# Two of four attention heads turned by DMA in the tiles of 15 to 5 blocks, and the attention result staged and stored unit by unit

### What does this kernel compute?

```
q, k = rope(x @ Wq.T), rope(x @ Wk.T); v = x @ Wv.T    # 16 heads of 128, 4 KV heads
scores = q @ k.T * 128**-0.5
scores = where(iq >= ik - 128, scores, -inf)           # causal, shifted by 128
attn   = softmax(scores) @ v
x = layernorm(x + attn @ Wo.T)
h = silu(x @ Wgate.T) * (x @ Wup.T)                    # FP4 weights, I = 5632
y = h @ Wdown.T;  y = y / sqrt(mean(y*y) + 1e-6)
x = layernorm(x + y)                                   # x is (4, 4096, 2048)
```

### Which lines change?

Units 36 to 59 (tiles of 15, 13, 11, 9, 7 and 5 blocks) now have their first two heads turned by DMA into the new tiles `Tsm`, and the other two on TensorE, two pairs of blocks to a group. For the two DMA heads an odd number of blocks is filled up to an even one, with the added block masked. Their probabilities stand in `Psml[0]` and `Psml[1]` alone. The products of the DMA heads with V come after those of the TensorE heads of the same unit. `Ost` becomes four tiles of one unit each, each stored on its own two units later.

```diff
--- before.py
+++ after.py
@@ -72,7 +72,18 @@
 CH0 = [0]
 for _r in range(NROW):
     CH0.append(CH0[-1] + U_CH[_r // 4])
-U_GRP = [(U_PAIR[u] + 1) // 2 if u < 32 else U_PAIR[u] for u in range(NU)]
+MIX0, MIX1 = 36, 60
+
+
+def two_turned(u):
+    return u < 32 or MIX0 <= u < MIX1
+
+
+def turned_before(u):
+    return min(u, 32) + max(0, min(u, MIX1) - MIX0)
+
+
+U_GRP = [(U_PAIR[u] + 1) // 2 if two_turned(u) else U_PAIR[u] for u in range(NU)]
 GRP0 = [0]
 for _u in range(NU):
     GRP0.append(GRP0[-1] + U_GRP[_u])
@@ -83,7 +94,7 @@
 def group_pairs(g):
     u = GRP_UNIT[g]
     j = g - GRP0[u]
-    return range(2 * j, min(2 * j + 2, U_PAIR[u])) if u < 32 else range(j, j + 1)
+    return range(2 * j, min(2 * j + 2, U_PAIR[u])) if two_turned(u) else range(j, j + 1)
 
 
 def on_dve(g):
@@ -101,7 +112,7 @@
 
 
 def by_dma(u, hh):
-    return u < 32 and hh < 2
+    return two_turned(u) and hh < 2
 
 
 def row_blocks(s):
@@ -230,7 +241,10 @@
     Qt = [sb(f"Qt{b}", 160 + 4 * b, [128, NH, 128], BF16) for b in range(2)]
     mask = [sb(f"mask{b}", 168 + 0.5 * b, [128, 2, 128], BF16) for b in range(2)]
     PTs = [sb(f"PTs{b}", 176 + 2 * b, [128, 512], F32) for b in range(4)]
-    Ost = [sb(f"Ost{b}", 184 + 4 * b, [128, NH, 128], BF16) for b in range(2)]
+    Ost = [sb(f"Ost{b}", 192 + b, [128, 4, 128], BF16) for b in range(4)]
+    Tsm = [[sb(f"Tsm{b}{hh}", kb + dk * hh, [128, 16, 128], BF16) for hh in range(2)]
+           for b, kb, dk in ((0, 184, 4), (1, 98, 4.25))]
+    Plate = [sb(f"Plate{hh}", 184 + 4 * hh, [128, 2048], BF16) for hh in range(2)]
 
     WO_KB = [116 + 4 * x for x in range(11)] + [20, 24, 28] + [52, 56]
     wo = [sb(f"wo{h}", WO_KB[h], [128, D], BF16) for h in range(NH)]
@@ -306,7 +320,7 @@
     dPT, dPT1, tH1 = sem("dPT"), sem("dPT1"), sem("tH1")
     gLp = sem("gLp")
     gNeg = sem("gNeg")
-    dOs = [sem("dOsA"), sem("dOsB")]
+    dOs = [sem(f"dOs{g}") for g in range(4)]
     tQK, tT, tAV = sem("tQK"), sem("tT"), sem("tAV")
     vS, vM, vRc, vEv = sem("vS"), sem("vM"), sem("vRc"), sem("vEv")
     aE, aEv = sem("aE"), sem("aEv")
@@ -359,9 +373,11 @@
         return (Sbig if s < 128 else Ssml)[s % 2]
 
     def P_row(s):
+        u, hh = divmod(s, 4)
+        if u > MIX1 and u % 2 and hh < 2:
+            return Plate[hh]
         if s >= 128:
-            return Psml[s % 8]
-        u, hh = divmod(s, 4)
+            return Psml[hh if by_dma(u, hh) else s % 8]
         return (Pd, Pbig[0], Pbig[3 * (u % 2) + 1], Pbig[3 * (u % 2) + 2])[hh]
 
 
@@ -400,7 +416,7 @@
         def group_box(g):
 
             u, js = GRP_UNIT[g], group_pairs(g)
-            return pair_rows(u, js[0]), (256 if u < 32 else 512) * len(js)
+            return pair_rows(u, js[0]), (256 if two_turned(u) else 512) * len(js)
 
 
         @blk.tensor
@@ -499,7 +515,7 @@
                         if e == 0:
                             te.wait_ge(dIf, 16)
                             te.wait_ge(aA, NVJ)
-                        h0 = 2 if u < 32 else 0
+                        h0 = 2 if two_turned(u) else 0
                         for j in group_pairs(e):
                             n = pair_rows(u, j)
                             for hh in range(h0, 4):
@@ -562,8 +578,8 @@
                             te.wait_ge(dPT, 16 * (u + 1))
                             te.wait_ge(dPT1, 16 * (u + 1))
                         g = u % 4
-                        w = 256 if u < 32 else 512
-                        h0 = 2 if u < 32 else 0
+                        w = 256 if two_turned(u) else 512
+                        h0 = 2 if two_turned(u) else 0
                         for j in group_pairs(e):
                             n = pair_rows(u, j)
                             c0 = 256 * (j - group_pairs(e)[0])
@@ -581,6 +597,21 @@
                                             start=False, stop=False)
                                     if jj == U_PAIR[u] - 1:
                                         ins.then_inc(tH1, 1)
+                            if MIX0 <= u < MIX1:
+                                for jj in range(max(0, 2 * j - U_PAIR[u]),
+                                                max(0, 2 * j + 2 - U_PAIR[u])):
+                                    n1 = pair_rows(u, jj)
+                                    if jj == 0:
+                                        te.wait_ge(dPT, 16 * turned_before(u + 1))
+                                        te.wait_ge(dPT1, 16 * turned_before(u + 1))
+                                    for t in range(2):
+                                        for hh in range(2):
+                                            ins = te.matmul(
+                                                bank(6)[:, 128 * hh:128 * hh + 128],
+                                                Tsm[u % 2][hh][:n1, 2 * jj + t, :],
+                                                Vs[jj // 2][:n1, 2 * (jj % 2) + t,
+                                                            128 * g:128 * g + 128],
+                                                start=False, stop=False)
                             for t in range(2):
                                 val = Vs[j // 2][:n, 2 * (j % 2) + t, 128 * g:128 * g + 128]
                                 last = j == U_PAIR[u] - 1 and t == 1
@@ -721,7 +752,11 @@
                 if s == 0:
                     sc.wait_ge(gLp, 1)
                 if mine and u >= 1:
-                    sc.wait_ge(dPT1 if hh else dPT, 16 * u)
+                    sc.wait_ge(dPT1 if hh else dPT, 16 * turned_before(u))
+                if u == MIX1 and hh < 2:
+                    sc.wait_ge(dPT1 if hh else dPT, 16 * turned_before(u))
+                if u == MIX1 + 1 and hh == 0:
+                    sc.wait_ge(tAV, GRP0[MIX1 - 1])
                 if s == 131:
                     sc.wait_ge(dPT1, 16 * 32)
                 if hh == 0 and u >= 2:
@@ -1177,9 +1212,9 @@
                         gp.dma_start(out=wo[h][:], in_=wo_in[h]).then_inc(dWo[h], 16)
                 gp.wait_ge(aO, u + 1)
                 gp.wait_ge(vRc, u + 1)
-                if g == 0 and k >= 2:
-                    gp.wait_ge(dOs[k % 2], 16 * (k // 2))
-                gp.tensor_tensor(Ost[k % 2][:, 4 * g:4 * g + 4, :],
+                if k >= 1:
+                    gp.wait_ge(dOs[g], 16 * k)
+                gp.tensor_tensor(Ost[g][:],
                                  Oraw[u % 2][:].rearrange("p (h q) -> p h q", h=4),
                                  rr[:, u % 4, :].unsqueeze(2).broadcast_to([128, 4, 128]),
                                  ALU.mult).then_inc(gO, 1)
@@ -1217,7 +1252,8 @@
             load_q(1)
 
             def load_on(k):
-                sy.wait_ge(dOs[k % 2], 16 * (k // 2 + 1))
+                for g in range(4):
+                    sy.wait_ge(dOs[g], 16 * (k + 1))
                 if k == 2:
                     sy.wait_ge(tQK, CH0[144])
                 elif k == 3:
@@ -1240,6 +1276,12 @@
                              in_=xres_in[ORD[k]][:, 512 * dg:512 * dg + 512]
                              ).then_inc(dXw[XW_B[job]], 16)
 
+            def store_o(u):
+                k, g = divmod(u, 4)
+                sy.wait_ge(gO, u + 1)
+                sy.dma_start(out=ond[k][:, 4 * g:4 * g + 4, :], in_=Ost[g][:]
+                             ).then_inc(dOs[g], 16)
+
             stored = 0
             for s in range(NROW + 9):
                 u = (s - 5) // 4
@@ -1250,10 +1292,8 @@
                     k, g = divmod(u, 4)
                     if g == 3 and k + 2 < NT:
                         load_q(k + 2)
-                    if g == 1 and k >= 1:
-                        sy.wait_ge(gO, 4 * k)
-                        sy.dma_start(out=ond[k - 1], in_=Ost[(k - 1) % 2][:]
-                                     ).then_inc(dOs[(k - 1) % 2], 16)
+                    if u >= 2:
+                        store_o(u - 2)
                     if u == 34:
                         sy.wait_ge(tAV, GRP0[32])
                         for b in range(2):
@@ -1278,6 +1318,13 @@
                         sy.wait_ge(tH1, u)
                     sy.dma_start_transpose(out=Td1[:, :2 * U_PAIR[u], :],
                                            in_=Pbig[0][:, :256 * U_PAIR[u]]).then_inc(dPT1, 16)
+                if s % 4 in (2, 3) and MIX0 <= s // 4 < MIX1:
+                    u, hh = s // 4, s % 4 - 2
+                    sy.wait_ge(aE, 4 * u + hh + 1)
+                    sy.wait_ge(tAV, GRP0[u - 1])
+                    sy.dma_start_transpose(out=Tsm[u % 2][hh][:, :2 * U_PAIR[u], :],
+                                           in_=Psml[hh][:, :256 * U_PAIR[u]]
+                                           ).then_inc(dPT1 if hh else dPT, 16)
                 while stored < NWJ and W_SLOT[4 * stored + 3] < s:
                     sy.wait_ge(vWe, stored + 1)
                     sy.dma_start(out=r1d[stored // 4][:, 512 * (stored % 4):
@@ -1318,8 +1365,8 @@
                 sy.wait_ge(dWs[b], 16 * STG_B.count(b))
             sy.wait_ge(tT, NGRP)
```

(4 more changed lines are left out.)

### What does the profiler show before the change?

How to read it: one execution, slowest core, us unless ns; L and a number is a source line. 1 busy time by engine, 2 the same in 40 slices (tenths; PEclk the granted TensorE clock), 3 DMA queues, 4 the chain that set the end, 5 groups by cost and what they waited for, 6 DMA issues and landing times.

```text
span 3397.8 us, 57244 instructions; the slowest of 8 cores (3395.4 to 3397.8 us)
## 1 busy us (share of the span) xinstructions
PE 3278.9 (97%) x20768; PEld 1819.7 (54%) x20768; DVE 2302.8 (68%) x4580; ACT 1076.3 (32%) x1365; POOL 87.8 (3%) x106
## 2 busy tenths in 40 slices
PE   6999989999988999999999999999999999999997
PEld 2776756766666766644444444444444444444443
DVE  2665679998888776466666665555576667655557
ACT  0000029998988766511111110000011111100113
POOL 0000000000001000100000000000000000000000
PEclk9999999999999999999999999999999999999998
DMA  9724225665666745594333321322232322211214
GB/s 166 133 54 78 55 63 104 122 127 103 113 115 115 127 78 103 111 211 126 95 93 97 94 87 38 90 63 63 66 112 87 97 81 87 75 53 38 63 39 178
DMA packets 421972, 322.59 MB, mean 95 GB/s; under 512 B 344640, under 2 KB 355008, under 8 KB 411840
## 3 DMA queue, kind: packets, MB, share of 16 engines
q1 hardware_dynamic: 413824, 281.17, 33.9%
q0 software_dynamic: 7872, 37.75, 7.1%
HBM read 212.96 MB, written 71.30 MB: 84 GB/s over the span
## 4 chain that ended last, share of the span: by engine, by line
PE 89%; DVE 5%; issue 4%; DMA 1%; ACT 1%; DVEq 0%; POOL 0%; ACTq 0%; another core or an unknown queue 0%; SPq 0%; POOLq 0%
PE ps L667 35%; PE ps L688 16%; PE ps L439 7%; PE ps L474 6%; PE ps L589 4%; PE ps L507 4%; PE ps L428 3%; PE ps L536 3%; PE ps L619 3%; PE ps L434 3%; DVE Sbig L916 3%; PE ps L577 1%; PE ps L594 1%; DMA wk<-wk_in 1%; PE ps L628 1%
## 5 line engine op out<-in xcount | busy, mean ns | idle before, releaser
L667 PE MATMUL ps<-x2T,dec 128*128 128x512 bf16 x5504 | 1188.3, 379 | 0.0
L667 PEld LDWEIGHTS ps<-x2T,dec 128*128 128x128 bf16 x5504 | 538.6, 98 | 649.4
L688 PE MATMUL ps<-dec,hT 128*128 128x512 bf16 x2592 | 560.8, 379 | 0.0
L916 DVE TENSOR_SCALAR_CACHE_REDUCE Sbig<-ps 128x1024 f32<-128x1024 f32 (+3 forms) x456 | 492.0, 1121 | 37.9 <-PE ps L474 19.8
L474 PE MATMUL ps<-K,Qt 128*128 128x512 bf16 (+2 forms) x1264 | 377.0, 366 | 43.6 <-DVE Sbig L916 30.8
L688 PEld LDWEIGHTS ps<-dec,hT 128*128 128x128 bf16 x2592 | 253.2, 98 | 307.3 <-issue 4.7
L979 DVE TENSOR_SCALAR dec<-X 128x512 uint16<-128x512 uint16 x792 | 183.3, 288 | 310.4 <-PE ps L688 198.7
L823 ACT ACTIVATE sil<-ps 128x512 f32<-128x512 f32 x176 | 95.8, 596 | 836.8 <-PE ps L667 831.0
L991 DVE TENSOR_TENSOR dec<-dec,X 128x2048 bf16<-128x2048 f16 x264 | 323.6, 1226 | 27.8 <-DVE dec L989 0.5
L589 PE MATMUL ps<-V,PTs 128*128 128x128 bf16 (+1 forms) x3120 | 288.8, 219 | 10.3 <-ACT Oraw L749 6.5
L731 ACT ACTIVATE Pbig<-Sbig,mneg 128x4096 bf16<-128x4096 f32 (+13 forms) x94 | 289.7, 3082 | 22.8 <-DMA Td1h<-Pbig 12.5
(11 more groups left out here) (115 smaller groups left out, 2910.5 us busy)
## 6 DMA issues: line engine op xcount, KB each, us to landing
X<-units_in SPq DMA_DIRECT2D x264, 256.0 KB, 2.7
xs<-x_in POOLq DMA_DIRECT2D x7, 2048.0 KB, 19.1
wq<-wq_in POOLq DMA_DIRECT2D x4, 2048.0 KB, 83.6
qd<-Qst SPq DMA_DIRECT2D x64, 128.0 KB, 1.8
Qt<-qd SPq DMA_DIRECT2D x16, 512.0 KB, 5.6
ond<-Ost SPq DMA_DIRECT2D x16, 512.0 KB, 3.6
wo<-wo_in POOLq DMA_DIRECT2D x16, 512.0 KB, 31.7
xw<-xres_in SPq DMA_DIRECT2D x32, 256.0 KB, 4.8
```

Source lines behind the costliest of these rows:

```text
L667: ins = te.matmul(bank(4 * (m % 2) + 2 * up + half), wt[:, n, 128 * b:128 * b + 128], x2T[:, 4 * n + b, 512 * half:512 * half + 512], star ...
L688: ins = te.matmul(bank(tt), hT[:, 11 * n + b, 128 * tt:128 * tt + 128], wt[:, n, :], start=(b == 0 and n == 0), stop=(b == 10 and n == 3))
L916: v.tensor_scalar(S_row(s)[:, 1024 * e:1024 * e + wid], sbuf2(n)[:, :wid], -SCALE, None, ALU.mult, ALU.min, accum_out=mm[:, s % 4, e:e + 1 ...
```

### How long did it take before?

| | before |
|---|---|
| median of 3 runs | 3407.21 us (3405.73 to 3963.02) |
| profiled execution | 3399.32 us, span 3397.8 us |
| PE busy over the span | 3278.9 us (97%) |
| DVE busy | 2302.8 us (68%) |
| ACT busy | 1076.3 us (32%) |
| share of PE in the chain that ended last | 89% |
| granted TensorE clock, all cores | 0.996 to 0.997 |
| short tiles, 1100 to 1300 us: PE / DVE / ACT busy | 191.37 / 145.70 / 144.82 of 200 us |
| short tiles, 1340 to 1400 us: PE / DVE / ACT busy | 58.22 / 34.79 / 37.13 of 60 us |
| first stage, 420 to 1100 us: PE / DVE / ACT busy | 625.07 / 604.90 / 565.92 of 680 us |

### Faster or slower?

Change in run time: +0.4%.

The changed kernel takes 3423.78 us (median of seven runs; 3416.82 us at the lowest) against 3407.21 us. Three of the seven runs of each kernel fell in a slower state of the chip, and the ratio compares the other four. It is 1.004 with a 95% interval of 1.0028 to 1.0052: slower by 0.4% or 14 us, where 0.7% faster was forecast. The profiled execution took 3423.78 us, its span is 3422.1 us.

The account below looks back on a forecast made before the run. TensorE was taken as the limit in the short tiles. From 3407 us, 27 us net of TensorE work came off and 3 us of new waits were added: 3383 us, range 3368 to 3402.

Parts of the forecast that it names:

- TensorE is the limit, so what is taken off it comes off the end nearly one for one: Short tiles, units 36 to 59: TensorE waits only some 10 us in 320, so the time falls by the net 27 us.
- The turn costs 0.151 us, the mask 0.199 us: TensorE, units 36 to 59: 264 transposes removed, 39.8 us; 48 mask matmuls added, 9.5 us, and score columns, 3.1 us.
- SyncE's queue keeps up, with 5.4 us to landing: 48 more DMA turns, each occupying the queue 3 to 4 us, fit since a unit lasts about 10 us.
- 3 us of new waits from the late products and the single source tile: Tiles of 7 and 5 blocks: turns await unit u-2's products, the next exponential awaits the landing; 3 us allowed.
- The stores by unit are off the path: Storing the result unit by unit costs perhaps a microsecond or two in the first stage.
- The strongest way to the other side: Turns collide with other queue transfers; units 36 to 59 each lose 3 us beyond a 1.1 us gain: about 3450 us.

Follow-up runs that it names:

- early products: In units 36 to 59 products with V issued one group earlier, against the kernel with the loads behind the turns of unit 36: ratio 1.0000 (0.9989 to 1.0010).
- the best kernel: Two source tiles for each DMA head in units 44 to 59, on top of moved loads and early products: ratio 0.9991 (0.9979 to 1.0004) against the kernel before.

### Why was the prediction wrong?

**The outcome.** The kernel became 0.4% slower, not 0.7% faster. The main cause is a stall of one place. At unit 32 GpSimd starts the load of all output weights, and until some 60 us later stores and turns on SyncE's queue are slow: two loads of the attention result held it for 28.4 and 12.9 us. The change put turns by DMA from unit 36 on into that queue, behind those loads. ScalarE, which needs the single source tile back, then sat idle for 16.7 us, TensorE waited 15.5 us, and for about 5 us after that it worked at half the clock, which cost some 2.5 us more. Between two neighbouring units the results fell back by 19 us. With the turns begun four units later the ratio went from 1.0040 to 1.0002. With half of the output weights left unloaded, and the order of the queue as changed, it also went to 1.0002.

**TensorE is the limit, so what is taken off it comes off the end nearly one for one.** This step failed. With the turns begun at unit 40 and the entry stall gone, 20 units whose work on TensorE shrank by about 17 us (200 turns of 0.110 us less 40 fillings of 0.113 us) gained 2 us. On the median core, from 1160 us to the end of attention, TensorE's waits rose from 9.0 to 19.7 us, and a lowered clock was worth 3.4 us, where it had not been lowered at all. The two large waits are put down to VectorE: the output projection for the eviction of its last job (11.3 us, against 5.1 us before) and the scores for VectorE's copy of the scores (7.0 us, against none). Part of this came from the DMA turns, as told below. The larger part stayed without them: with the products issued earlier and two source tiles for each DMA head, ScalarE waited for no turn in this stretch and the clock was full, yet TensorE still waited 14.9 us, and the same 20 units gained 8 us of the 17. So TensorE was at its limit by a small margin only. That VectorE's latencies do not shrink with TensorE's work, and come into the open when fewer matmuls lie between them, is read from the waits; no run removed them.

**The turn costs 0.151 us, the mask 0.199 us.** Both were taken as busy time over count, and both are too high. A group's busy time also holds the ends of its pipeline, which overlap the next group: from 1125 to 1440 us of the kernel before, the busy times of four groups of matmuls alone (130.5, 84.4, 83.2 and 42.3 us) add up to 340 us in a stretch of 315. The chain of waits shows four turns in 0.44 us, 0.110 us each, a mask in 0.06 us, and four 128x512 matmuls in 0.86 us, so a quarter of one is 0.054 us. So 264 turns are 29.0 us and not 39.8, 48 masks 2.9 us and not 9.5, and 48 blocks of keys 2.6 us and not 3.1: 23.5 us net, where 27 were forecast. The errors cancelled in part, and that was luck. PE's busy time over the span fell by 24.4 us.

**SyncE's queue keeps up, with 5.4 us to landing.** This is the step that turned the sign. The numbers behind it were of turns issued from 902 to 1040 us, all ahead of the weight burst; the same trace of before had the loads of the result holding the queue for 27.5 and 30.8 us at 1071 and 1101 us, just ahead of unit 36. The average of the queue was fine and its worst stretch was where the change begins.

**3 us of new waits from the late products and the single source tile.** The mechanism was there and its size was too small. SyncE waited 72.1 us for products, and ScalarE 38.3 us for landings outside the entry. Most of that was covered by work that TensorE had in hand, but not all. In the tile of 5 blocks, one of those where the prediction had looked for it, a load of the attention result held the queue of core 0 for 6.7 us, ScalarE waited 8.1 us for the turn behind it and TensorE 4.0 us, and the clock fell again. With the turns begun at unit 40 this second stall set the results back by 3.6 us, and it is gone with early products and two source tiles (0.6 us). These two steps together, on top of the kernel with the loads of the result moved behind the turns of unit 36, took the ratio from 1.0020 to 0.9991, with intervals that don't meet, and were worth some 5 us in the traces from unit 34 to unit 63. The 3 us were the allowance for all new waits; TensorE's rose by 33.4 us on core 0, 15.5 of them at the entry.

**The stores by unit are off the path.** Right for the stores alone: they gave a ratio of 1.0002 (0.9991 to 1.0012). Not so beside the turns: in the kernel with the loads moved behind the turns of unit 36, it was one of these stores, 128 KB, that held the queue for 14.1 us just ahead of the turns, and the results still fell back by 10.9 us there.

**The strongest way to the other side.** The prediction named a collision of the turns with other transfers on the queue, as a loss of 3 us in each of the 24 units beyond a gain of 1.1 us, and about 3450 us. The collision is what happened, but not as an even loss: 19 us fell in one place, and the 16 units behind it earned 8 us of them back. Its number was also not what it says: 24 units that lose 3 us net give 3479 us, and 3450 us is the loss of 3 us less the gain.

**The sum as measured.** On core 0, up to its last unit: 23.5 us off TensorE, 33.4 us of new waits, some 2.5 us of half clock behind the entry, at most 4.9 us in two later stretches (granted clock 0.85 from 1360 to 1370 us and 0.66 from 1410 to 1420 us), and 1.2 us by which this execution was already late at unit 34. That gives 18.5 us, against 19.2 us measured. After attention this core loses 5.6 us more, and cores 1 to 3 lose 3.0 to 5.7 us, while cores 4 to 7 gain 0.8 to 1.0 us. The first four had a granted clock of 0.88 to 0.96 in five to nine windows of 10 us there with TensorE busy throughout, 5 to 7 us of clock in all; the other four had none. Nothing in the change sets one half of the cores apart, so this is not counted as its price, though no run shows what lowered the clock.

**What stays open.** Of the 17 us taken off TensorE from unit 40 on, the best kernel gained 8 us, and its waits account for 6 more (14.9 against 9.0 us). Some 3 us are not explained. No run had both an entry without a stall and two source tiles, so what the change could earn at its best was not measured.

### What carries over to other kernels?

Before work is put on a DMA queue that others use, look at how long each issue holds that queue at the hour when the new ones come, not at the median landing time elsewhere: during a burst from another engine's queue an issue can hold it many times as long (28.4 us against 2.1 us for one load here). Give such work a late start or a spare buffer at the place of the burst, and at every later place where something long stands ahead of it in the queue. When one engine at 97% is relieved, count the latencies of its partners between two of its jobs, since here they took over after a few per cent. And take the price of a short matmul from the chain, not from its group's busy time.

### What did the runs show of the hardware?

- A store of 128 KB held SyncE's queue for 14.10 us during the weight loads and for 0.37 us after them; a load with its turn held it for 28.41 us against 2.11 us. Halving the other queue's loads brought the same issue from 28.41 to 14.26 us. The load of Q was issued in 0.53 us in the same stretch.
- ScalarE's waits for DMA can be nearly free while TensorE has work in hand: the 17.0 us that the slowest core still had with early products were removed without a change of the time that can be told from noise. A single wait of 6.9 or 8.1 us was not free: TensorE ran dry for 2.6 and 4.0 us, and its clock fell.
- Where a 128x512 matmul took 0.43 us behind the stall and 0.22 to 0.23 us later, four f32 turns took 0.85 us and then 0.44 us: both follow the clock.
- In one execution the four cores of one half of the chip had a granted clock of 0.88 to 0.96 in windows at the same places, with TensorE busy throughout, and the other four had 1.00.
